# All scores, then all values, each as a 2x2 block product of seven products

## What was changed

K's 4,096 keys by 1,024 elements, and V likewise, are cut in 2x2 blocks of (tiles by halves), and so are the rows; seven products of block sums replace eight products. Sums of K's and V's blocks (S1, S2, S4, T1, T2, T4) are kept in SBUF beside the blocks, S3 and T3 overwrite a block, so K takes 112 KB per partition, and V takes its place when all scores are made. GELU's rows go to DRAM (gd) in between, and come back a pair of tiles at a time (Gp). Scores run in five chunks of 6 or 8 tiles, values in 16 pairs. Where products add to different results, ScalarE copies the bank to SBUF between them, and VectorE adds the rest. In the values pass ScalarE squares the loaded pair in eight instructions of 128x1024 and GpSimd adds them. The row normalisation of the first layer norm moves from ScalarE to GpSimd. The feed-forward part keeps its matmuls; its weights are cast to bf16 in DRAM ahead. The halo row's value sums run in pairs 1 to 11, 16 times four VectorE instructions of 128x512.

```diff
 HC = 1
-T0 = [sum(TILES[:c]) for c in range(NCH)]
-NT = sum(TILES)
-ITEMS = [n + (1 if c == HC else 0) for c, n in enumerate(TILES)]
+T0 = [2 * sum(HALF[:c]) for c in range(NCH)]
+ITEMS = [2 * n + (1 if c == HC else 0) for c, n in enumerate(HALF)]
 Q0 = [sum(ITEMS[:c]) for c in range(NCH)]
-NQ = sum(ITEMS)
...
+A11, A12, A21, A22, S1, S2, S4 = range(7)
+S3 = A21
...
+        def add_squares(e, q, i):
+            e.wait_ge(sq, 8 * q + i + 1)
+            if i > 1:
+                e.wait_ge(ac, 9 * q + i - 1)
+            e.tensor_tensor(out=acc, in0=acc, in1=sqb[i % 2], op=ALU.add).then_inc(ac, 1)
+
+        def fold_squares(e, q):
+            e.wait_ge(ac, 9 * q + 7)
+            e.tensor_tensor(out=acc[:, 0:512], in0=acc[:, 0:512], in1=acc[:, 512:1024], op=ALU.add
+                            ).then_inc(ac, 1)
+            e.wait_ge(ac, 9 * q + 8)
+            e.tensor_tensor(out=acc[:, 0:256], in0=acc[:, 0:256], in1=acc[:, 256:512], op=ALU.add
+                            ).then_inc(ac, 1)
+
...
+                    duo = (2 * k, 2 * k + 1)
+                    for j in duo:
+                        g = KP * c + j
+                        if c == 0:
+                            e.wait_ge(k_ld[j], 16)
+                        if g >= 4:
+                            e.wait_ge(g21, g - 3)
+                        product(bank(g % 4), A11, B11, c, j, True).then_inc(p1, 1)
+                    for j in duo:
+                        g = KP * c + j
+                        e.wait_ge(tmix, 4 * c + 1)
+                        if c == 0:
+                            e.wait_ge(kmix, 4 * j + 1)
+                        if g >= 2:
+                            e.wait_ge(s12, g - 1)
+                        product(bank(4 + g % 2), S1, T1, c, j, True).then_inc(p5, 1)
+                    for j in duo:
+                        g = KP * c + j
+                        e.wait_ge(tmix, 4 * c + 2)
+                        if c == 0:
+                            e.wait_ge(kmix, 4 * j + 2)
+                        e.wait_ge(c1, g + 1)
+                        product(bank(g % 4), S2, T2, c, j, False).then_inc(p6, 1)
+                    for j in duo:
+                        g = KP * c + j
+                        if c == 0:
+                            e.wait_ge(kmix, 4 * j + 4)
+                        e.wait_ge(c5, g + 1)
+                        product(bank(4 + g % 2), S4, B22, c, j, False).then_inc(p3, 1)
+                    for j in duo:
+                        g = KP * c + j
+                        e.wait_ge(tmix, 4 * c + 3)
+                        e.wait_ge(cu, g + 1)
+                        product(bank(g % 4), S3, T3, c, j, False).then_inc(p7, 1)
+                    for j in duo:
+                        g = KP * c + j
+                        if g >= 2:
+                            e.wait_ge(s11, g - 1)
+                        product(bank(6 + g % 2), A12, B21, c, j, True).then_inc(p2, 1)
+                    for j in duo:
+                        g = KP * c + j
+                        e.wait_ge(tmix, 4 * c + 4)
+                        e.wait_ge(s22, g + 1)
+                        product(bank(g % 4), A22, T4, c, j, False).then_inc(p4, 1)
...
+        def square(e, q, i):
+
+            e.wait_ge(G_ld[q % 2], 16 * (q // 2 + 1))
...
+            x = Gp[q % 2][:, 4 * i:4 * i + 4, :].rearrange("p k w -> p (k w)")
+            if i == 0:
+                if q > 0:
+                    e.wait_ge(l2, q)
+                e.activation(out=acc, in_=x, func=AF.Square).then_inc(sq, 1)
+            else:
+                k = 9 * q + i
+                if i >= 3:
+                    e.wait_ge(ac, k - 2)
+                elif q > 0:
+                    e.wait_ge(ac, 9 * q - 3 + i)
+                e.activation(out=sqb[i % 2], in_=x, func=AF.Square).then_inc(sq, 1)
+
+        def gelu_blocks(e, q, part=None):
+
+            G = Gp[q % 2].rearrange("p (k o) w -> p k o w", o=2)
+            a11, a12, a21, a22 = G[:, :, 0, 0:128], G[:, :, 1, 0:128], G[:, :, 0, 128:256], G[:, :, 1, 128:256]
+            if part in (None, 0):
+                e.wait_ge(G_ld[q % 2], 16 * (q // 2 + 1))
+                if q > 0:
+                    e.wait_ge(q5, q)
+                e.tensor_tensor(out=Sc[0], in0=a21, in1=a22, op=ALU.add).then_inc(gmix, 1)
+                e.wait_ge(gmix, 4 * q + 1)
+                if q > 0:
+                    e.wait_ge(q6, q)
+                e.tensor_tensor(out=Sc[1], in0=Sc[0], in1=a11, op=ALU.subtract).then_inc(gmix, 1)
+            if part in (None, 1):
+                e.wait_ge(sq, 8 * (q + 1))
+                e.tensor_tensor(out=a21, in0=a11, in1=a21, op=ALU.subtract).then_inc(gmix, 1)
+            if part in (None, 2):
+                if q > 0:
+                    e.wait_ge(q3, q)
+                e.wait_ge(gmix, 4 * q + 2)
+                e.tensor_tensor(out=Sc[2], in0=a12, in1=Sc[1], op=ALU.subtract).then_inc(gmix, 1)
...
+        def m_pool(e):
+            for q in range(NP):
+                if q + 1 < NP:
+                    for i in range(1, 6):
+                        add_squares(e, q + 1, i)
+                e.wait_ge(v2, 2 * q + 1)
+                root_and_shift(e, st2[0], 128).then_inc(nb2, 1)
+                if q + 1 < NP:
+                    add_squares(e, q + 1, 6)
+                    add_squares(e, q + 1, 7)
+                if q == HALO_END:
+                    e.wait_ge(hr, 3)
...
+        def m_tensor(e):
+            for q in range(NP):
+                G = Gp[q % 2].rearrange("p (k o) w -> p k o w", o=2)
+                left, mid, right = bank(q % 2), bank(4 + q % 2), bank(2 + q % 2)
...
+                product(left, lambda j: G[:, j, 0, 0:128], B11, True).then_inc(q1, 1)
+                e.wait_ge(gmix, 4 * q + 1)
+                if q == 0:
+                    e.wait_ge(s12, NG)
+                elif q >= 2:
+                    e.wait_ge(t12, q - 1)
+                product(mid, lambda j: Sc[0][:, j, :], T1, True).then_inc(q5, 1)
+                e.wait_ge(gmix, 4 * q + 2)
+                e.wait_ge(d1, q + 1)
+                product(left, lambda j: Sc[1][:, j, :], T2, False).then_inc(q6, 1)
+                if q >= 2:
+                    e.wait_ge(t11, q - 1)
+                product(right, lambda j: G[:, j, 1, 0:128], B21, True).then_inc(q2, 1)
+                e.wait_ge(gmix, 4 * q + 3)
+                e.wait_ge(du, q + 1)
+                product(left, lambda j: G[:, j, 0, 128:256], T3, False).then_inc(q7, 1)
+                e.wait_ge(gmix, 4 * q + 4)
+                e.wait_ge(d5, q + 1)
+                product(mid, lambda j: Sc[2][:, j, :], B22, False).then_inc(q3, 1)
+                e.wait_ge(s_const, 3)
+                e.wait_ge(ac, 9 * (q + 1))
+                if q == 0:
+                    e.wait_ge(s11, NG)
+                else:
+                    e.wait_ge(v2, 2 * q)
+                for h in range(2):
+                    m = e.matmul(psm[:, h:h + 1], acc[:, h * 128:(h + 1) * 128], ones, start=True, stop=True)
+                m.then_inc(l2, 1)
+                e.wait_ge(t22, q + 1)
+                product(left, lambda j: G[:, j, 1, 128:256], T4, False).then_inc(q4, 1)
...
+        def m_scalar(e):
+            def residual(t):
...
+            for q in range(NP):
+                if q > 0:
...
+                e.wait_ge(q1, q + 1)
+                if q > 0:
+                    e.wait_ge(x1, 2 * q - 1)
+                e.copy(yL[:, 0:512], bank(q % 2)).then_inc(d1, 1)
+                if q > 0:
+                    norm2(2 * q - 2)
+                e.wait_ge(q5, q + 1)
+                if q > 0:
+                    e.wait_ge(x1, 2 * q)
+                e.copy(yR[:, 512:1024], bank(4 + q % 2)).then_inc(d5, 1)
+                if q > 0:
+                    norm2(2 * q - 1)
+                e.wait_ge(q6, q + 1)
+                e.copy(yL[:, 512:1024], bank(q % 2)).then_inc(du, 1)
+                if q + 1 < NP:
+                    for i in range(8):
+                        square(e, q + 1, i)
+                if q == HALO_END + 2:
+                    e.wait_ge(hr, 9)
...
+                residual(2 * q)
+                e.wait_ge(q4, q + 1)
+                e.copy(yR[:, 0:512], bank(q % 2)).then_inc(d21, 1)
...
+        def m_vector(e):
...
+            def tail(q):
+
+                attn_stats(2 * q + 1)
+                x1_stats(2 * q)
+                attn_rows(2 * q + 1)
+                x1_stats(2 * q + 1)
...
+            for q in range(NP):
+                if q > 0:
+                    tail(q - 1)
+                if q + 1 < NP:
+                    gelu_blocks(e, q + 1, 0)
+                else:
+                    b_mix(e, 0, part=0)
+                e.wait_ge(q2, q + 1)
+                e.wait_ge(d1, q + 1)
+                e.tensor_tensor(out=yL[:, 0:512], in0=bank(2 + q % 2), in1=yL[:, 0:512], op=ALU.add
+                                ).then_inc(t11, 1)
+                e.wait_ge(q7, q + 1)
+                e.wait_ge(d5, q + 1)
```

(160 more changed lines are left out.)

1452 lines of the change are left out of this document (771 added, 681 removed).

## The program it belongs to

```python
def _layernorm(x, axis=-1, eps=1e-5):
    m = jnp.mean(x, axis=axis, keepdims=True)
    v = jnp.var(x, axis=axis, keepdims=True)
    return (x - m) / jnp.sqrt(v + eps)
...
        scores = jnp.einsum('bld,sd->bls', inputs, key_param_tokens)
        g = jax.nn.gelu(scores, approximate=False)
        l2 = jnp.linalg.norm(g, axis=-1, keepdims=True)
        w = g / l2 * jnp.sqrt(jnp.asarray(g.shape[-1], g.dtype))
        return jnp.einsum('bls,sv->blv', w, value_param_tokens)
...
            x_prev = jnp.concatenate([jnp.zeros((B, 1, C), x.dtype), x[:, :-1, :]], axis=1)
            xr = mu_r * x + (1.0 - mu_r) * x_prev
            xk = mu_k * x + (1.0 - mu_k) * x_prev
            r = jax.nn.sigmoid(jnp.einsum('btc,dc->btd', xr, W_r))
            k = jnp.einsum('btc,dc->btd', xk, W_k)
            k_act = jnp.square(jax.nn.relu(k))
            out = r * jnp.einsum('btc,dc->btd', k_act, W_v)
...
    x = x + _layernorm(_L0_attn_ref(_layernorm(x, axis=-1), L0_attn_key_param_tokens, L0_attn_value_param_tokens), axis=-1)
    x = x + _layernorm(_L0_ffn_ref(_layernorm(x, axis=-1), L0_ffn_W_r, L0_ffn_W_k, L0_ffn_W_v, L0_ffn_mu_r, L0_ffn_mu_k), axis=-1)
```

## Where the time went without the edit

| what | value |
|---|---|
| median of 3 runs | 1378.42 us (1377.88 to 1381.28) |
| the profiled execution, slowest core | 1382.2 us span |
| TensorE matmul (PE) busy | 1260.7 us, 91% |
| VectorE (DVE) busy | 659.7 us, 48% |
| ScalarE (ACT) busy | 552.2 us, 40% |
| GpSimd (POOL) busy | 183.2 us, 13% |
| chain that ended last: PE, DMA, DVE | 76%, 8%, 5% |
| granted TensorE clock, mean of the core | 0.968 of full speed |
| PE busy in 200 to 300 us | 96.20 us |
| PE busy in 300 to 933 us | 598.31 us |

### Profiler output for the unedited kernel

The page is one execution under the profiler, slowest core; times in us unless marked ns, Lnnn a source line. Parts: engine busy times, 40 slices in busy tenths (PEclk is TensorE's granted clock), DMA queues, the critical chain, the costliest instruction groups (busy, mean ns, idle before and its releaser), DMA issues.

```text
span 1382.2 us, 18875 instructions; the slowest of 8 cores (1371.3 to 1382.2 us)
## 1 busy us (share of the span) xinstructions
PE 1260.7 (91%) x5990; PEld 592.1 (43%) x5990; DVE 659.7 (48%) x1126; ACT 552.2 (40%) x871; POOL 183.2 (13%) x298
## 2 busy tenths in 40 slices
PE   3975979989989997969989999999976999999996
PEld 2432445434434444446434434444432444444442
DVE  2421343643743555234352343343365876677734
ACT  4630253363155135134462264254131544344442
POOL 4100100210210112010010111100100111111111
PEclk9998989999999998999999999999998999999998
DMA  8997431221221130232313221212946653555331
GB/s 184 175 169 122 116 99 32 91 84 39 95 97 23 70 114 1 55 107 62 103 35 70 92 84 31 92 62 34 182 113 132 154 145 114 109 123 124 122 122 62
DMA packets 98963, 132.70 MB, mean 96 GB/s; under 512 B 68353, under 2 KB 68353, under 8 KB 97074
## 3 DMA queue, kind: packets, MB, share of 16 engines
q1 hardware_dynamic: 92578, 108.43, 27.6%
q0 software_dynamic: 6288, 23.07, 10.6%
HBM read 96.55 MB, written 41.98 MB: 100 GB/s over the span
## 4 chain that ended last, share of the span: by engine, by line
PE 76%; DMA 8%; DVE 5%; issue 3%; SPq 2%; ACT 2%; POOL 1%; another core or an unknown queue 1%; DVEq 0%; ACTq 0%; POOLq 0%
PE ps_o L370 29%; PE ps_s L343 24%; PE ps_v L758 8%; PE ps_k L729 7%; PE ps_r L743 7%; DMA K_sb<-kT 3%; DMA xa<-xin 3%; SPq L633 2%; DMA x1d<-xres 1%; DMA xres<-xin 1%; DVE acc L577 1%; DVE xr L662 1%; DVE st L484 1%; DMA L<-ln2d 1%
## 5 line engine op out<-in xcount | busy, mean ns | idle before, releaser
L343 PE MATMUL ps_s<-lnT,K_sb 128*128 128x512 bf16 (+3 forms) x2304 | 462.8, 364 | 53.7 <-ACT gT L453 47.7
L370 PE MATMUL ps_o<-V_sb,gT 128*128 128x512 bf16 x2048 | 450.9, 382 | 20.9 <-DMA V_sb<-vv 15.3
L343 PEld LDWEIGHTS ps_s<-lnT,K_sb 128*128 128x128 bf16 x2304 | 229.0, 100 | 286.9 <-issue 77.5
L370 PEld LDWEIGHTS ps_o<-V_sb,gT 128*128 128x128 bf16 x2048 | 201.0, 99 | 265.4 <-issue 30.6
L577 DVE TENSOR_TENSOR acc<-acc,sq 128x512 f32<-128x512 f32 (+3 forms) x270 | 170.9, 633 | 181.2 <-ACT sq L433 175.3
L453 ACT ACTIVATE gT<-ps_s 128x512 bf16<-128x512 f32 (+3 forms) x288 | 157.6, 547 | 146.2 <-PE ps_s L343 146.0
L433 ACT ACTIVATE sq<-gT 128x512 f32<-128x512 bf16 (+3 forms) x288 | 165.6, 578 | 57.6 <-DVE acc L577 56.1
L242 POOL TENSOR_TENSOR st<-st,mhalf 128x1 f32<-128x1 f32 x97 | 72.5, 748 | 834.0 <-DVE st L509 387.5
L411 ACT ACTIVATE xres<-xres,st 128x1024 f32<-128x1024 f32 x32 | 36.8, 1151 | 268.9 <-POOL st L245 264.7
L758 PE MATMUL ps_v<-Wv_sb,kact 128*128 128x512 bf16 x512 | 118.3, 385 | 11.3 <-DVE yb L808 11.3
L484 DVE BATCH_NORM_STATS2 st<-ps_o 128x6 f32<-128x512 f32 x32 | 22.4, 699 | 215.9 <-PE ps_o L370 215.8
(11 more groups left out here) (65 smaller groups left out, 623.4 us busy)
## 6 DMA issues: line engine op xcount, KB each, us to landing
xres<-xin SPq DMA_DIRECT2D x34, 512.0 KB, 3.8
x1d<-xres SPq DMA_DIRECT2D x32, 512.0 KB, 2.6
x1b<-x1d SPq DMA_DIRECT2D x32, 512.0 KB, 4.8
out<-ob SPq DMA_DIRECT2D x32, 512.0 KB, 3.3
xa<-xin SPq DMA_DIRECT2D x30, 512.0 KB, 5.0
V_sb<-vv POOLq DMA_DIRECT2D x8, 1024.0 KB, 79.1
ln2d<-ln2b SPq DMA_DIRECT2D x32, 256.0 KB, 2.2
K_sb<-kT POOLq DMA_DIRECT2D x7, 1024.0 KB, 34.3
```

The costliest lines, as they stand in the source:

```text
L343: m = e.matmul(pss[g % 3][:, 0:n], K_sb[:, kt * D + d * 128:kt * D + (d + 1) * 128], lnT[:, d * 512:d * 512 + n], start=(d == 0), stop=(d ...
L370: m = e.matmul(pso[(T0[c] + j) % 2][:, h * 512:(h + 1) * 512], gT[:, kt * 512 + j * 128:kt * 512 + (j + 1) * 128], V_sb[:, kt * D + h * 51 ...
```

## On the chip

The kernel now needs 23.4% more time.

The changed kernel takes 1703.33 us, the median of five runs (1701.92, 1702.03, 1703.33, 1703.44 and 1863.85); the kernel before took 1379.64 us beside it. The ratio is 1.234, with a 95% interval of 1.2323 to 1.2358: 324 us slower.

A forecast was written before the change was run, and what follows sets the result against it. The prediction took a ring of waits in the values pass, not TensorE, as the limit: 1378 - 114 + 310 + 45 = 1619, less 30 us for K and V waits, gives 1590 us, range 1500 to 1680.

The forecast's parts named there:

- The matmuls saved, 114 us: Scores and values: cutting both to seven block products out of eight takes away 114 us of matmul time.
- The ring of 45 us: Values pass: a ring of waits through the engines takes some 45 us per pair, 21 us over TensorE's own time.
- the four products: Values pass: after the copy frees TensorE, products six, two, seven and three take 14 us, ending the ring.
- 15 times 21: Values pass: the ring's 21 us over TensorE's own time, fifteen times over, put at 310 us.
- Contention between GpSimd and VectorE: Whole kernel: contention was taken, together with startup waits, as about even, with no time added.
- squares and five additions: Values pass, in the ring: five GpSimd additions and the squares around them take about 17 us.
- The estimate for a GpSimd addition: Values pass: one GpSimd addition of 128x1024 was estimated at 2.4 to 2.8 us.
- The halo sums, 45 us: Values pass: 64 half rows at about 0.7 us stand in the ring too and add 45 us.
- Startup and contention as about even: Whole kernel: startup waits and contention were taken as about even, adding nothing to the sum.
- less 30 us for K and V waits: Scores and values: 30 us taken off the sum of 1619 for waits for K and V that go.

## Looking back

### Why the forecast was wrong in size

The forecast was slower, 1590 us with a range of 1500 to 1680; the kernel took 1703.33 us against 1379.64. The direction and the mechanism were right; several terms of the sum were not.

**The main cause** was named: in the values pass TensorE does not set the pace, but a ring of waits through all four engines. The next pair's squares start only after this pair's sum matmul, which reads the same tile; GpSimd adds them at 2.45 us each; VectorE waits for the last square before it finishes this pair's first tile; and the statistics, root and residual of two tiles in turn, with the first one's row update between them, come before the copy that lets TensorE go on. In the trace TensorE waited 352.2 us for that copy, more than the whole loss of 324 us. The order of the waits is at fault, not the amount of work: giving the folded sums a tile of their own, with every engine busy as long as before, brought the kernel from 1703 to 1564 us. Leaving out seven of eight squares and their additions brought it to 1453 us; with all squares kept and their additions on VectorE instead of GpSimd it took 1603 us. With all work kept and a better order on every engine the values pass fell from 816.8 to 604.0 us.

**The matmuls saved, 114 us**: half right. The scores' matmuls fell from 462.8 to 404.2 us busy, 59 us, as expected. The values' fell only from 450.9 to 434.0 us, where seven eighths would be 394.5. After these waits TensorE restarts at the lower of its two clock levels. Three stretches of the changed kernel, before, at and after such a restart (stretch, its length, busy time of TensorE, weight loads, VectorE, ScalarE and GpSimd, granted clock, DMA share, GB/s):

```profile
1245.00:1272.00 27.00, 1.59 (x8) 0.51 (x6) 15.74 (x23) 6.00 (x7) 15.10 (x13) 0.60 0.19 54
1272.00:1279.00 7.00, 6.45 (x19) 2.42 (x20) 4.39 (x7) 3.50 (x5) 4.99 (x6) 0.59 0.29 112
1279.00:1292.00 13.00, 13.00 (x64) 6.19 (x63) 2.42 (x3) 2.88 (x4) 0.35 (x1) 1.00 0.31 102
```

The granted clock is 0.60 and 0.59 through the wait and the restart, then 1.00: near half, the 1.2 GHz level, and then the 2.4 GHz level. The 16 matmuls of the first product behind the wait took 6.15 us at that restart, and the same number 3.62 us later in the same pair. In the fifteen pairs that wait, the first 16 matmuls behind the wait took 5.70 us in the mean: 5.42 to 6.37 in fourteen of them, and 3.61 in the one where matmuls of the halo row ran just before. That is 2.1 us a pair. The Trainium skill, page "TensorE: Matmul & The Clock Gate", Part 1, describes two levels, 1.2 and 2.4 GHz, chosen by how busy the array has been; the trace agrees, the half level standing behind idle time of some 25 us.

**The ring of 45 us**: right in its links, 1.9 us short. The forecast followed each link, from the small sum matmul over squares, additions, the first tile's statistics, root, residual and row update and the second tile's up to its residual, to the copy and the four products behind it, and the chain of waits shows the same ones. (The links as it lists them add up to 43.1 us and not to some 45, and 15 times 21 is 315 and not 310; both are small.) Without fifteen of the halo row's sixteen value sums, eleven rounds made no step of the halo row, and their mean was 46.9 us. The missing piece is about that restart: the four products took 16.2 us instead of 14. It is most of what the matmul saving lacks too (15 x 2.1 = 31 of 39.5 us) and is counted once. Contention between GpSimd and VectorE, put at nothing, stretched rows of the ring and of the halo sums by 31 us; squares and five additions, at 15.7 us instead of 17, made up for part of it. The estimate for a GpSimd addition, 2.4 to 2.8 us, held: 2.45 us in the mean, one every 2.49 us on the ring. The Trainium skill, page "GPSIMD Engine Reference", section "Elementwise — side-by-side cycle accounting", has 4497 ns for twice the columns; half of it, an estimate, is 2.25 us, and the trace's 2.34 us at the least agrees within 5%.

**The halo sums, 45 us**: the place in the ring was right, the size was not. Leaving out fifteen of sixteen shortened the values pass by 58 us. The first instruction of one, right behind a row update, took 2.82 us where it takes 0.75 without additions on GpSimd. Not in the sum at all were the steps that finish the halo row, in pairs 11 to 13. TensorE waited 20.6 us for one of them, but that wait stands in place of the usual one for the copy; what the three rounds cost is read without the fifteen halo sums, 155.6 us instead of 3 x 46.9, or 15 us.

**Startup and contention as about even, less 30 us for K and V waits**: this step failed, and it is the largest miss. The forecast of 1590 us leaves 1590 - 744 - 370 = 476 us for the scores pass (744 for the values pass, 15 x 45 + 24 + 45; 370 for the feed-forward part as before). It took 523.5 us, 48 us more. The three casts of the feed-forward weights, DRAM to DRAM, held the GELU stores and stopped TensorE for 52.4 us in one piece; issued later, one by one, they cost nothing: the scores pass took 471.5 us and the kernel 1650.8 us. The waits for V did not all go either: the stretch ahead of the first sum matmul and the one behind the last took 36 us together instead of 24, with 8.3 us of waits for V in them.

The sum closes. The values pass took 816.8 us instead of 744: 29 us more for fifteen rounds of 46.9 instead of 45 us, 13 for the halo sums, 19 for the halo row's other steps (15 for the three rounds that finish it, 4 for the one sum left in), and 12 ahead of the first round and behind the last. The scores pass took 48 us more, the feed-forward part 8 less. Together they are 113 us, as between 1590 and 1703. The 29, the 13 and the 19 are read from the run without fifteen of the halo sums, the rest from the changed kernel.

Whether the seven products can still be worth their price is open. With all work kept and the order changed, the values pass fell to 604.0 us and the kernel to 1457.65 us, 5.3% over the one before (1.0526, 1.0482 to 1.057).

### What to carry to other kernels

When an engine's load per round is cut, write down the longest ring of waits of one round before believing the new load: follow each instruction to what it waits for in the same round and, through reused tiles and program order, in the next one. Here TensorE, VectorE and GpSimd were busy for 27, 22 and 25 us a pair, and a round took 47 to 55 us. A single-buffered accumulator that joins two rounds may cost more than all the arithmetic saved (here 139 us, against the 76 us by which TensorE's busy time on scores and values fell); and large DRAM to DRAM copies should be issued where no store that frees a buffer stands behind them.

### What the runs showed of the hardware

- A VectorE instruction with two inputs in SBUF that began during a GpSimd addition was stretched: a row update of 128x1024 took 1.98 us instead of 1.29, and an instruction of a halo sum, 128x512, which had to wait for the rest of the addition, took 2.82 us instead of 0.75. With the additions on VectorE both took the short time in every pair. Other VectorE instructions were not held up: statistics of 128x512, with one input in SBUF, took 0.69 us also where they began during one of GpSimd's folding additions, and additions of 128x384 with one input in PSUM took 0.56 us beside a GpSimd tensor_scalar. The Trainium skill, page "SBUF — State Buffer", section "SBUF: two separate sides", says that a VectorE instruction with two SBUF inputs and a GpSimd one take a shared port as an exclusive lock, and the loser blocks; the trace agrees (2.82 against 0.75 us). The time of the loser shows as a longer row in the profile, not as idle time.
- A GpSimd tensor_scalar with two per-partition scalars, 128x1024 from float32 to bf16, took 3.83 us in the mean of 30, longer than the two-input addition of the same size (2.45 us).
- Three DMA copies with packets of 26 KB on one queue delayed stores of 384 KB on another queue, which otherwise land in 3.7 us, by about 50 us (the longest took 59.0 us to land) while they took 91.5% of the DMA engines' time, from 183 to 243 us.
